# Zero products in TensorE's waits, four rows of combine weights, and a new order at the ends of attention

**Profiler page.** How to read it: one execution, slowest core, us unless ns; L and a number is a source line. 1 busy time by engine, 2 the same in 40 slices (tenths; PEclk the granted TensorE clock), 3 DMA queues, 4 the chain that set the end, 5 groups by cost and what they waited for, 6 DMA issues and landing times.

```text
span 558.3 us, 11741 instructions
## 1 busy us (share of the span) xinstructions
PE 494.2 (89%) x4411; PEld 337.2 (60%) x4413; DVE 368.9 (66%) x813; ACT 228.2 (41%) x507; POOL 155.1 (28%) x261
## 2 busy tenths in 40 slices
PE   8998889946988989999759999999999647899996
PEld 3676566624765447777546666666665436666662
DVE  6886166653765696887255766676676585488876
ACT  1446453203463203776653333323332233656661
POOL 4354501114642304886501101011110241021110
PEclk9999689998996997999769999999999775999999
DMA  8950003430000000000101232332423010112321
GB/s 289 292 117 5 19 8 115 155 113 1 4 2 1 2 0 2 5 2 4 39 0 63 81 118 89 109 110 87 130 86 94 21 38 1 40 60 92 114 85 48
DMA packets 31266, 36.84 MB, mean 66 GB/s; under 512 B 2408, under 2 KB 25712, under 8 KB 31216
## 3 DMA queue, kind: packets, MB, share of 16 engines
q1 hardware_dynamic: 30048, 34.58, 20.5%
q10 hardware_dynamic: 1168, 1.58, 0.9%
HBM read 35.50 MB, written 0.66 MB: 65 GB/s over the span
## 4 chain that ended last, share of the span: by engine, by line
PE 73%; DVE 8%; issue 7%; POOL 5%; ACT 4%; DMA 2%; SPq 0%; POOLq 0%; ACTq 0%; DVEq 0%
PE psum L553 70%; DVE x_tok L1740 2%; DMA wT<-in_projections 1%; DVE x_norm L1475 1%; POOL rstd_slot L1354 1%; PE psum L676 1%; POOL rstd L1304 1%; DVE raw_max L1493 1%; DMA w_dn<-in_L_ffn_down_proj 1%; PE psum L559 1%; POOL k_blk L1317 1%; POOL w_up_lo L1368 1%; PE psum L754 0%; DVE stats L1465 0%; ACT w_up_hi L1132 0%
## 5 line engine op out<-in xcount | busy, mean ns | idle before, releaser
L553 PE MATMUL psum<-xT_hi,w_up_lo 128*128 128x512 f32 x224 | 127.6, 569 | 11.3 <-DVE hid L1595 4.7
L553 PE MATMUL psum<-hid,w_dn 128*128 128x512 f32 x224 | 112.4, 594 | 4.1 <-DMA w_dn<-in_L_ffn_down_proj 3.0
L1368 POOL TENSOR_TENSOR w_up_lo<-w_up,w_up_hi 128x512 fp32r<-128x512 f32 (+1 forms) x32 | 38.9, 1217 | 229.0 <-ACT w_up_hi L1132 228.8
L1168 ACT ACTIVATE act_out<-psum 128x512 f32<-128x512 f32 x80 | 47.5, 597 | 119.7 <-PE psum L553 119.7
L1595 DVE TENSOR_TENSOR hid<-act_out,psum 128x512 f32<-128x512 f32 x80 | 54.8, 686 | 59.9 <-ACT act_out L1168 57.1
L553 PE MATMUL psum<-xT_lo,w_up_hi 128*128 128x512 f32 x224 | 91.0, 406 | 0.0
L553 PE MATMUL psum<-xT_hi,w_up_hi 128*128 128x512 f32 x224 | 90.8, 405 | 0.0
L1613 DVE TENSOR_TENSOR hid<-hid,comb_row 128x512 f32<-128x512 f32 x80 | 68.4, 864 | 4.2 <-DMA comb_row<-combine 2.6
L553 PEld LDWEIGHTS psum<-xT_hi,w_up_lo 128*128 128x128 f32 x224 | 44.3, 198 | 41.8 <-issue 30.6
L553 PEld LDWEIGHTS psum<-xT_hi,w_up_hi 128*128 128x128 f32 x224 | 44.3, 198 | 26.5 <-issue 20.7
L1493 DVE TENSOR_REDUCE raw_max<-psum 128x8 f32<-128x512 f32 x64 | 41.2, 686 | 26.0 <-PE psum L553 26.0
(11 more groups left out here) (195 smaller groups left out, 766.8 us busy)
## 6 DMA issues: line engine op xcount, KB each, us to landing
comb_row<-combine SPq DMA_DIRECT2D x29, 512.0 KB, 3.7
v_blk<-in_value_zeros SPq DMA_DIRECT2D x2, 2048.0 KB, 18.0
w_up<-in_L_ffn_w SPq DMA_DIRECT2D x32, 128.0 KB, 2.1
w_dn<-in_L_ffn_w SPq DMA_DIRECT2D x16, 128.0 KB, 3.9
w_up<-in_L_ffn_mlp_w SPq DMA_DIRECT2D x8, 256.0 KB, 2.7
hid<-in_ctx SPq DMA_DIRECT2D x2, 512.0 KB, 15.4
w_up<-in_L_ffn_gate_up_proj SPq DMA_DIRECT2D x8, 128.0 KB, 2.1
w_dn<-in_L_ffn_mlp_w SPq DMA_DIRECT2D x8, 128.0 KB, 2.2
```

Source lines behind the costliest of these rows:

```text
L553: return nc.tensor.matmul(o, l, r, start=start, stop=stop)
L1168: act.activation(act_out[:, u, :], bank[2 * u][:, :], ACT.Silu).then_inc(silu_ready, 1)
L1368: pool.tensor_tensor(w_up_lo[:, slot, 0:m], w_up[:, slot, 0:m], w_up_hi[:, slot, 0:m].bitcast(F32), ALU.subtract).then_inc(w_lo_ready[f], 1)
```

**Old kernel.**

| what | before |
|---|---|
| time, median of 3 runs (range) | 558.7 us (554.3 to 559.04) |
| the profiled execution, its own time | 560.26 us |
| span of the profiled execution | 558.3 us |
| TensorE busy | 494.2 us, 89%, 4,411 products |
| TensorE's granted clock, mean over the span | 0.925 of full |
| VectorE / ScalarE / GpSimd busy | 368.9 / 228.2 / 155.1 us |
| chain that ended last, share of TensorE | 73% |

**Reference program.**

```python
x = x + tanh(g_xattn[0]) * attention0(layernorm(x), ctx)     # 16 heads, rotary, mask
x = x + tanh(g_ffn[0])   * top2_of_8_experts(layernorm(x))   # silu(x@g) * (x@u) @ down
x = x + tanh(g_xattn[1]) * attention1(layernorm(x), ctx)     # 16 heads, mask
x = x + tanh(g_ffn[1])   * (self_attention(h) + top2_of_8_linear_experts(h))  # h = layernorm(x)
x = x + tanh(g_xattn[2]) * attention2(layernorm(x), ctx)     # 16 heads
# 16 experts, each takes its 32 best tokens of a sequence of 64; router = silu(h@w1) @ w2
x = x + tanh(g_ffn[2])   * expert_choice(layernorm(x))
x = x + tanh(g_xattn[3]) * one_head_attention(layernorm(x), ctx)
x = x + tanh(g_ffn[3])   * (rms-normed top2_of_8_experts, clipped swiglu)(layernorm(x))
```

**Modification.**

1. `keep_warm(n, b)` issues n products of zeros (bfloat16, 128x128 by 128x512, the same as the opening's) into bank b. Calls of it are put in TensorE's program at 20 places or so: 20 products before the transposes after each of the three layer norms that stand outside the pipeline (28 at the last), 15 at the start of `mha(1)` and 9 at that of `mha(2, 3)`, 2 or 4 a step in the drains, and a few in the one-head attention and before the last router. They come to about 157 products in all. Each stands ahead of a wait, in a bank that is free there.
2. `EARLY_UPS` goes from (1, 2, 0) to (0, 2, 0). The first `up` of `ffn(0)` moves out of the drain of `mha(0)`; the two of `ffn(1)` move out of the drain of `mha(2, 3)` to behind both halves of the second router's hidden product. ACT does the first two silus of `ffn(1)` around the second hidden silu, and DVE the first two products ahead of the choice router (three more, instead of three in all, stand inside it).
3. The weight splits of the drains start two steps earlier on ACT and on GpSimd. In `ffn(0)` and the others, ACT's split of the second expert pair stands ahead of copying the first row.
4. `comb_row` has four slots for `ffn(0)` and `ffn(2)` (two are kept for `ffn(1)`, where the experts run in a hardware loop). A row is fetched when the row four experts back is used up, and `load_down(2)` of `ffn(0)` is issued earlier. To make room, `gt` and `p3` now lie in `lin` and in `comb_row`; the zeroing of `p3` moves from before `ffn(0)` to before `ffn(1)`.

```diff
-EARLY_UPS = (1, 2, 0)
+EARLY_UPS = (0, 2, 0)
+WARM_T = (2, 4, 4, 2)
...
-        comb_row = sb("comb_row", [P, 2, T])
+        comb_row = sb("comb_row", [P, 4, T])
...
-        p3 = sb("p3", [P, NT, P])
+        p3 = comb_row[:, 2, :].rearrange("p (t k) -> p t k", t=NT)
...
-                if while_draining and end - 2 < i < end + 5:
+                if while_draining and end - 4 < i < end + 5:
                     while_draining(i - end - 1)
...
-                    if isinstance(e, int) and e < 2:
+                    rows = 2 if f == 1 else 4
+                    if isinstance(e, int) and e < rows:
                         after(sp, hid_ready, pair0)
                     else:
-                        sp.wait_ge(hid_ready, pair0 + finished(f, e - 2))
+                        sp.wait_ge(hid_ready, pair0 + finished(f, e - rows))
...
                 if f == 0:
                     load_up(5, 1)
+                    spread(2, 2)
                     load_up(6, 0)
-                    spread(2, 0)
+                    spread(3, 3)
+                    load_down(2, 0)
                     load_up(7, 1)
-                    for e in range(3, FFN_E[f]):
-                        spread(e, e % 2)
+                    for e in range(4, FFN_E[f]):
+                        spread(e, e % 4)
                         load_down(e - 1, (e - 1) % 2)
...
             def transposes_of_x(n, src, half):
+                keep_warm(((20, 0), (20, 8))[n == 7][half], 2 if n == 7 else 0)
                 pe.wait_ge(xn_ready, NT * n + 4 * half + 4)
...
+            def keep_warm(n, b):
+                for _ in range(n):
+                    mm(bank[b][:, :], zero_bf[:, :].broadcast_to([P, P]), zero_bf[:, :].broadcast_to([P, HALF]))
...
             def mha(*calls, while_draining=None, opening=None):
                 if calls[0] > 0:
+                    if calls[0] == 1:
+                        keep_warm(6, 6)
                     pe.wait_ge(proj_ready, count[0])
                 def scores(m, t, g):
+                    if begin > 0 and g - begin in (1, 2):
+                        keep_warm((6, 3)[g - begin - 1], 6)
                     pe.wait_ge(blocks_ready, 2 * g + 2)
...
                     if six:
+                        if t > 4:
+                            keep_warm(0 if now else WARM_T[m], 6)
                         pe.wait_ge(xn_ready, NT * n + t + 1)
...
+                    if two and not one:
+                        keep_warm(3, 0)
                     if two:
                         attended(*two)
...
             def first_drain(k):
...
-                if k == 2:
-                    early_ups(0, states[0])
...
             def last_drain(k):
                 if k == 0:
                     router_hidden(0)
-                if k == 2:
-                    pe.wait_ge(xT_ready, NT * NEXT_LN[3] + 5)
-                    early_ups(1, states[1])
+                if k == 1:
+                    keep_warm(3, 6)
...
             mha(2, 3, while_draining=last_drain)
             router_hidden(1)
+            early_ups(1, states[1])
...
             for half in range(2):
+                keep_warm(2 - 2 * half, 2)
                 pe.wait_ge(xT_ready, NT * 6 + 4 * half + 4)
...
             for g in range(2):
+                keep_warm(6 - 4 * g, 3 - g)
                 pe.wait_ge(p3_ready, g + 1)
...
+                keep_warm(2, 3 - g)
                 pe.wait_ge(p3T_ready, g + 1)
...
             router(2, gate_w[:, 2, :], range(4, NT))
+            keep_warm(4, 4)
```

On ACT, DVE and GpSimd:

```diff
                 def hook(k):
-                    if k == -1:
-                        for slot in range(2):
-                            split_up(f, 0, slot)
+                    if k in (-3, -2):
+                        split_up(f, 0, k + 3)
...
                         if first:
-                            between(j)
                             if j == 3 * chunks:
                                 split_up(f, 1, 0)
+                            between(j)
...
             split_x(1, 1)
+            silu(1, states[1], 0, 0)
             router_hidden(1)
+            silu(1, states[1], 0, 1)
             router_2()
...
                 def hook(k):
-                    if k in (0, 1):
-                        split_up(f, k, k + 1)
+                    if k in (-2, -1):
+                        split_up(f, k + 2, k + 3)
...
-            link(pool.memset(p3[:, :, :], 0.0))
...
             mha(2, 3, while_draining=early_splits(1))
+            pool.wait_ge(hid_ready, ffn_states()[1][0])
+            link(pool.memset(p3, 0.0))
             ffn(1)
...
             split_x(1, 1)
-            choice_router(lambda j: product(1, states[1], 0, j))
-            ffn(1, states[1], 3)
+            for j in range(2):
+                product(1, states[1], 0, j)
+            choice_router(lambda j: product(1, states[1], 0, 2 + j))
+            ffn(1, states[1], 5)
```

More of the change, by code:

```diff
@@ L197, in behind, with rows_before @@
     return e, j
+def rows_before(f, row):
+    count = 0
+    for g in range(f):
+        slots = 2 if g == 1 else 4
+        count += sum(1 for n in range(1, FFN_E[g]) if n % slots == row)
+    return count
 def ring_slot(f, e, j):
@@ L285, in build @@
         logits = sb("logits", [P, NT, 8])
-        gt = sb("gt", [P, NT, 8, 8])
         rank = sb("rank", [P, NT, 8])
@@ L313, in build @@
         lin = sb("lin", [P, 2, HALF])
+        gt = lin[:, 0, :].rearrange("p (t e f) -> p t e f", t=NT, e=8)
         hid = sb("hid", [P, RING, HALF])
@@ L367, in build @@
         tiles_psum, tiles_ready = sem("comb_tiles_psum"), sem("comb_tiles_ready")
-        comb_stored, comb_loaded = sem("comb_stored"), [sem("even_comb_loaded"), sem("odd_comb_loaded")]
+        comb_stored, comb_loaded = sem("comb_stored"), [sem(f"comb_row_{n}_loaded") for n in range(4)]
         up_psum, silu_ready, product_ready, hid_ready, down_psum = (sem(n) for n in (
@@ L392, in wait_for_weights @@
                 eng.wait_ge(row_ready, 2 * f + half + 1)
+            elif half == 0 and f == 1:
+                eng.wait_ge(comb_loaded[slot], 16 * (rows_before(f, slot) + (1 + e if slot else e)))
             elif half == 0:
-                before = ffn_states()[f][1] // 2
-                eng.wait_ge(comb_loaded[slot], 16 * (before + 1 + e if slot else before - f + e))
+                n = 2 * e + slot
+                eng.wait_ge(comb_loaded[n % 4], 16 * (rows_before(f, n % 4) + n // 4 + (1 if n % 4 else 0)))
         def xT_bank(m, t):
@@ L530, in two_experts @@
                                 load_up(2 * ep + slot + 3, 1 - slot)
-                            spread(2 * ep + slot, slot)
+                            spread(2 * ep + slot, slot if f == 1 else (2 * ep + slot) % 4)
                             load_down(2 * ep + slot, slot)
@@ L560, in transposes_of_x @@
                 last.then_inc(xT_psum, 4)
+            def keep_warm(n, b):
+                for _ in range(n):
+                    mm(bank[b][:, :], zero_bf[:, :].broadcast_to([P, P]), zero_bf[:, :].broadcast_to([P, HALF]))
             pe.wait_ge(zero_set, 1)
-            for _ in range(WARM):
-                mm(bank[7][:, :], zero_bf[:, :].broadcast_to([P, P]), zero_bf[:, :].broadcast_to([P, HALF]))
+            keep_warm(WARM, 7)
             def projected(n, w, src, half, b):
@@ L799, in hook @@
                     if k >= 0:
+                        keep_warm(1 if k else 0, 6)
                         pe.wait_ge(xT_ready, NT * NEXT_LN[m] + 4 + k)
@@ L947, in _, with second_drain @@
             normed_and_projected(2, (wT[:, 5, :],))
-            mha(1, while_draining=early_router(1, 1))
+            def second_drain(k):
+                early_router(1, 1)(k)
+                if k == 0:
+                    keep_warm(3, 0)
+            mha(1, while_draining=second_drain)
             pe.wait_ge(xT_ready, NT * 4)
@@ L1153, in router_hidden, with silu, ffn @@
                 act.activation(r1[:, half * HALF:(half + 1) * HALF], bank[4 + half][:, :], ACT.Silu).then_inc(r1_ready, 1)
-            def ffn(f, state, between):
+            def silu(f, state, e, j):
+                n = state[0] + 4 * FFN_C[f] * e + j
+                act.wait_ge(up_psum, n + 1)
+                after(act, product_ready, n - 1)
+                act.activation(act_out[:, j % 2, :], bank[2 * (j % 2)][:, :], ACT.Silu).then_inc(silu_ready, 1)
+            def ffn(f, state, between, done=0):
                 chunks = FFN_C[f]
@@ L1164, in body @@
                         u, ej, slot = j % 2, j % per, k // 2
-                        act.wait_ge(up_psum, n + 1)
                         if f < 2:
-                            after(act, product_ready, n - 1)
-                            act.activation(act_out[:, u, :], bank[2 * u][:, :], ACT.Silu).then_inc(silu_ready, 1)
+                            if not first or j >= done:
+                                silu(f, state, e, j)
                         else:
+                            act.wait_ge(up_psum, n + 1)
```

(5 more changed lines are left out.)

**Outcome.** Change in run time: -2.7%.

| | before | after |
|---|---|---|
| median (range, runs) | 557.25 us (554.3 to 559.04, 4) | 542.27 us (539.25 to 544.22, 4) |
| ratio, 95% interval | | 0.9731 (0.9665 to 0.9798) |
| span of the profiled execution | 558.3 us | 542.3 us |
| TensorE busy, products in the trace | 494.2 us, 4,411 | 507.7 us, 4,553 |
| mean granted clock | 0.925 | 0.981 |

The kernel is 15 us faster, 2.7%, at 542.27 us against a forecast of 543.

What follows compares the result with a forecast made beforehand. TensorE was taken to bound the kernel, busy 89% of the span. Gains of 10 (clock), 4 (early pairs) and 4 (splits, down weights) less 2 (overrun) make 16 us, so 543 us, range 532 to 554.

Steps and rivals of the forecast that it cites:

- zeros that overrun: Short waits at norm seams and in the drains: zero products last longer than the wait, 2 us taken off the gain.
- The clock: Seams between stages: of some 30 us slow TensorE work on the path, two thirds run at full clock, giving back 10 us.
- Where it pays: Slow TensorE work on the path: 13 us, 8 us and 9 us at three groups of seams, some 30 us of 84.
- 13 us of slow work on the path: Around the one-head attention and the last router: 13 us of the some 30 us of slow TensorE work on the path.
- 8 us to the second attention's end and the projections behind it: At that place: 8 us of the some 30 us of slow TensorE work on the path.
- 0.28 us for a zero product: Cost per zero product, from 24 in the opening taking 6.7 us; 20 take 5.6 us against a longest norm wait of 4.8.
- The early up pairs: Before the choice router: two moved pairs no longer delay the last transposes and a 3.9 us wait goes, about 4 us.
- the wait of 3.9 us on the first product: TensorE's wait that the reordering removes, counted within the about 4 us for moving the two early pairs.
- The step that failed: Before the choice router: the two early pairs no longer delay the last transposes, part of about 4 us.
- Splits, rows and down weights: Earlier splits and earlier down weights of the first experts remove most of TensorE waits of 2.3 and 3.0 us, about 4 us.
- Four row slots matter little beyond that: Row slots: little gain beyond the about 4 us for earlier splits and earlier down weights.
- The strongest way to a slower kernel: Seams stay at half clock, zero products take some 0.45 us each, 157 come to 70 us, about 568 us; slower 0.06.

**Why the prediction was right, and where only the sum was.**

The prediction gave 543 us, from 10 us for the clock, 4 for moving the early up pairs, 4 for earlier splits and down weights, less 2 for zeros that overrun. The kernel takes 542.27 us (557.25 before). The main cause has two halves, each shown by undoing it. With the weight splits, the row slots and the transfers put back to their old order, the kernel took 548.93 us, 6.7 more; with the zero products taken out, 546.87, 4.6 more. Neither alone makes the 15 us. By the profiled executions, 8.8 of the 16.0 us lie up to the end of the first feed forward part, and they are the new order's: that part took 119.1 us before, 110.3 in the whole change and 110.2 without the zero products. The zeros' clearest part is the one-head attention and the last router, 2.9 us. Around the second router, 4.9 us, either alone gives most of it (3.2 the zeros, 4.0 the order).

**The clock, right in net.** TensorE ran about 84 us of the span at the half clock, during and behind its waits; with the zeros 21 us are left. Added alone to the kernel before, the zeros gave 8.6 us (549.30), and 10 - 2 = 8 were predicted. On top of the new order they give 4.6. The Trainium skill says the same of the cause: TensorE: Matmul & The Clock Gate, section "HAM oscillation — how this bites in real kernels", tells that a wait for data lets the clock drop and that the work behind it starts cold; it has a transfer as the wait. This case's trace agrees, with VectorE's norm as the wait: four transposes took 1.11 us behind a wait of 4.84 and 0.65 once the wait was filled.

**Where it pays was partly mis-sized.** I gave 13 us of slow work on the path to the one-head attention and the last router, which by my reckoning (two thirds of it at twice the speed) is 4.3 us. That stretch went from 33.86 to 30.99 us, 2.9 us, and there the gain is the zeros' in every pair of runs (33.45 without them, 30.99 with). I gave 8 us to the second attention's end and the projections behind it. At the first norm seam and the second attention the clock rose from 0.90 to 1.00 and the stretch grew from 56.17 to 57.24 us: the attention's first scores came 1.3 us earlier with the zeros than without, and the zeros between the transposes of its drain, which then come every 1.74 us instead of every 1.2 to 1.4, took 1.2 of that back. In the first attention's drain, at full clock in both, the zeros cost 1.15 us. These two drains alone make 2.4 us of overrun, more than the 2 us I took off; its sum over the kernel was not measured by itself. At the norm seams there was none: I had counted 0.28 us for a zero product from the opening, and it took 0.23, so 20 of them fitted the wait of 4.8.

**The early up pairs, wrong.** I expected 4 us: the pairs no longer hold up the transposes before the choice router, and the wait of 3.9 us on the first product goes. The wait did go. But with the pairs put back in the drain the kernel took 543.50 us, 1.2 more, which the intervals do not tell from nothing, and with the old splits moving all the early pairs gave 0.4 us (549.30 to 548.93). The step that failed is the first: the last transpose stood at 265.9 us with the pairs moved and at 266.1 with them in the drain. The pairs had held it up in the kernel before, where it came 103.5 us behind the second router's logits and some of the products between the transposes ran at the half clock; with the zeros alone, the pairs where they were, it already came at 98.0, and 98.4 in the whole change. So I had in part counted the same time twice, once for the clock and once for the move. And the pairs now delay the router itself: its second product starts at 274.4, not at 269.0. The spread of the first row, which waits for both the router and the pairs, comes at 286.99 in one order and 286.78 in the other.

**Splits, rows and down weights, right and too small.** Predicted 4 us, measured 6.7 (5.7 of it seen in the first feed forward part, 50.0 against 44.35 us). I had added up TensorE's waits for the split's low part (2.3 us) and for the down weights (3.0). ACT's split of the second expert pair used to stand behind three copies that wait for the router, and TensorE waited 1.85 us for it (0.43 now). What I left out is what follows such waits: with the splits at their old places that part ran at a clock of 0.97, not 1.00, and its 209 products kept TensorE busy for 44.6 us instead of 42.9. With the slots and transfers alone put back, the kernel took 543.76 us, so the splits' places are worth 5.2 us by the medians, 3.4 by the ratios and 3.4 in that part. "Four row slots matter little beyond that" holds: 1.5 us by the medians, 2.9 by the ratios, 2.3 in that part, through down weights that no longer stand right behind a late row (1.8 us to landing for the last ones, not 3.42). They are the last experts' weights, not the first ones' that the prediction named. GpSimd's splits in the last attention's drain are no part of the gain, though they show up as waits: with the old places ACT waited 1.53 us there for a scale and shift and TensorE 2.3 us for ACT's copy, yet the last transpose came no later than in the whole change (98.0 and 98.4 us behind the second router's logits).

Undone one by one, the three parts add up to 4.6 + 6.7 + 1.2 = 12.5 us of 15, since zeros and new order mend some of the same waits. Put on one after another they add up: 8.6 for the zeros, 0.4 for the early pairs, 6.7 for the rest, 15.6 us in all. The first up pair of `ffn(0)` out of its drain was not tried alone. The strongest way to a slower kernel, a clock that stays at half under the zeros, did not occur: a zero product cost 0.23 us at the seam behind `ffn(1)`. Its 568 us does not follow from its numbers either: 70 us of zeros less 64 of idle time would be 564.

That the sum came within a microsecond owes something to chance: one term of 4 us fell away and another was 2.7 too small.

**What to carry to other kernels.**

Products of zeros in TensorE's waits buy time where TensorE's own work on the path follows the wait (2.9 us in a stretch that ran at 0.69), and nothing where they overrun short waits (drain steps of 1.74 us instead of 1.2 to 1.4) or where a better order has removed the wait already, even if the mean clock rises: look at the stretch's length, not at its clock. Where an engine does both a link of the chain that TensorE waits for and a weight split for later, look at what stands ahead of the link; the wait is booked to the last link, perhaps on another engine. Then see whether the end of the chain moves: a wait of 2.3 us came and went here and the last transpose stayed where it was. Moving work out of the way of a critical chain gained little here (0.4 to 1.2 us): its new place is in front of the next link of the same chain. Before two remedies are added up, ask whether both remove the same wait.

**What was not expected.**

- The half clock is cheap. Taking out the zeros brings back 40 us of slow time (61 against 21 us by the mean clocks 0.944 and 0.981) and costs 4.6 us by the medians.
- The new order alone restores some clock: without any zeros beyond the opening's four executions had 0.941 to 0.947, the kernel before in the same set 0.928 to 0.943, and the first 64.8 us are at 1.00, where before had 0.93 up to the same event. Which edit does that was not tried.
- The clock differs from run to run of one kernel, and the time goes with it: the kernel before took 552.77 us at 0.947 and 559.22 at 0.934 in one set, the changed one 539.25 at 0.994 and 544.22 at 0.981.
